# First stage of a perceiver kernel: context loaded in column parts, work moved between engines, film weights multiplied together, keys stacked later

### What does this kernel compute?

```python
xn = layernorm(x)
s = softmax_over_top32(q(xn) @ k(ctx))         # 4 heads; 32 largest scores of each row, the others left out
c = mean_over_heads(s) @ ctx                   # (64, 192) for each batch
ct = gate * (c @ Wv)                           # (64, 256)
scale_in, shift_in = split(ct @ W_film_in + b_film_in)
scale_out, shift_out = split(ct @ W_film_out + b_film_out)
u = norm(xn) * (1 + scale_in) + shift_in
y = s4d(u)                                     # convolution by a kernel made from A, C and dt
xt = xn + y * (1 + scale_out) + shift_out
x = x + norm(xt + mlp(norm(xt)))
```

### Which lines change?

- The transposed context of batch 0 is loaded in two column parts (0 to 1023, the rest), each with its own semaphore; batch 1's comes behind. The bias rows are issued from ScalarE's queue later in its list. Film weights are loaded ahead of the untransposed context.
- TensorE turns Wv and multiplies it with both film weights (`film_weights`), ScalarE copies the products back over the film weights, scaled by the gate, with the biases as one more row; this stands between `mean(0)` and the exponential of the rest of unit 1. The later products `context_values`, `film_rows` and the copy of `ctT` go, as does GpSimd's work on the bias rows.
- The diagonal matrices of row scales are written by ScalarE; the mask products, the angles and the powers' base go to ScalarE and GpSimd.
- Unit 3's probabilities are made from the marker that MATCH_REPLACE8 wrote (one VectorE operation in each of three column groups) in place of a second exponential and a subtraction. `mean` and `gather` go in the same three groups. Five sets of matmuls on ones are added (`warm_tail`).
- The keys of batch 1 are stacked after stage C and no longer before it. C's scratch lies elsewhere, and so C no longer waits for the stacking.
- Several semaphores are merged.

```diff
...
+        GROUPS = (range(0, 5), range(5, 10), range(10, NJ))
+        GROUP_BANK = (4, 5, 4)
+        def mean_at(c):
+            return (c if c < 5 else c - 5) * T
...
+            def warm_tail(n):
+                for _ in range(n):
+                    mm(PS[:, 7, 0:P], ones[:], ones[:], start=True, stop=True)
...
                 for n, (o, js) in enumerate(banks):
+                    if r == 0 and n == 2:
+                        pe.wait_ge(S["ctxT0_in"], 32)
                     mm(o, q0, ctxT[b][:, 0, js], start=True, stop=False)
                     if r == 0 and n == 0:
-                        pe.wait_ge(S["qctx"], 2)
+                        pe.wait_ge(S["head_sb"], head_copied("qctx1"))
                     if n == 0:
                         pe.wait_ge(S[f"bias{b}_in"], 16)
...
-            def context_values(b):
-                bs = slice(b * T, (b + 1) * T)
-                if b == 0:
-                    pe.wait_ge(S["kv_lo"], 13)
-                    pe.wait_ge(S["wB_in"], 16 * 3)
-                pe.wait_ge(S["cx_out"], b + 1)
-                for o in range(2):
-                    os_, at = slice(o * P, (o + 1) * P), o * P + b * T
-                    mm(PS[:, 7, at:at + T], wB["wv0"][:, 0, os_], CX[:, 0, bs], start=True, stop=False)
-                    i_ = mm(PS[:, 7, at:at + T], wB["wv0"][0:CD1, 1, os_], CX[0:CD1, 1, bs], start=False, stop=True)
-                i_.then_inc(S["B_ct_psum"], 1)
-            def film_rows(f):
-                pe.wait_ge(S["made"], MADE["film_rows"])
-                pe.wait_ge(S["lag_raw"], 2)
-                mm(PS[:, FILM_BANK[f], :], ones[0:1, :], row_of[("film_in", "film_out")[f]], start=True, stop=False)
+            def film_weights_turn():
+                pe.wait_ge(S["wB_in"], 16 * 4)
+                pe.wait_ge(S["scores_sb"], 3)
+                for k in range(2):
+                    ks = slice(k * P, (k + 1) * P)
+                    pe.transpose(PS[:, 3, k * CD:k * CD + P], wB["wv0"][:, 0, ks], ident)
+                    i_ = pe.transpose(PS[:, 3, k * CD + P:(k + 1) * CD], wB["wv0"][0:CD1, 1, ks], ident[0:CD1, 0:CD1])
+                i_.then_inc(S["wv_psum"], 1)
...
+            def film_weights():
+                pe.wait_ge(S["wvT"], 1)
+                for f in range(2):
+                    for c, r in enumerate((P, CD1)):
+                        i_ = mm2(PS[0:r, 2 * f + c, :], [wvT[:, k, c * P:c * P + r] for k in range(2)],
+                                 [wB["film"][:, f, k, :] for k in range(2)])
+                i_.then_inc(S["wv_psum"], 1)
 
             score(0)
             score(1)
             score(2)
 
             pe.wait_ge(S["scores_sb"], 2)
-            pe.wait_ge(S["valid_diag"], 1)
-            mm(PS[:, 5, 448:448 + B], ones[32:32 + B, :], small[32:32 + B, 8:8 + B], start=True, stop=True
-               ).then_inc(S["valid_psum"], 1)
             for n in range(9):
                 pe_key(pe, mm, n)
             pe.wait_ge(S["kv_lo"], 7)
-            mean(0)
+            for g in range(len(GROUPS)):
+                mean(0, g)
+            film_weights_turn()
+            film_weights()
+            pe_key(pe, mm, 9)
             score(3)
-            pe_key(pe, mm, 9)
             pe_key(pe, mm, 10)
-            mean(1)
+            for g in range(len(GROUPS)):
+                mean(1, g)
             turn_powers(0)
             pe_key(pe, mm, 11)
             turn_powers(1)
             pe_key(pe, mm, 12)
             pe_key_low(pe, mm, 12)
-            gather(0)
+            for g in range(len(GROUPS)):
+                gather(0, g)
             gathered_turn(0)
+            pe.wait_ge(S["kv_lo"], 13)
+            warm_tail(6)
             turn_powers(2)
             turn_powers(3)
-            mean(2)
+            for g in range(len(GROUPS)):
+                mean(2, g)
             lag_products(0)
             lag_products(1)
-            context_values(0)
+            warm_tail(4)
             kernel_dft(pe, mm, 0)
             kernel_dft(pe, mm, 1)
-            for f in range(2):
-                film_rows(f)
-            mean(3)
-            gather(1)
+            warm_tail(2)
+            mean(3, 0)
+            mean(3, 1)
+            gather(1, 0)
+            mean(3, 2)
+            gather(1, 1)
+            gather(1, 2)
+            warm_tail(2)
             gathered_turn(1)
-            context_values(1)
+            warm_tail(2)
...
+            def exps_tops(r):
+                q = r % 2
+                act.wait_ge(S["tops"], r + 1)
+                nc.scalar.activation(topx[:, q, :], tops[:, q, :], ACT.Exp, bias=rowst[:, q, 0:1],
+                                     accum_out=rowst[:, q, 1:2]).then_inc(S["zsum"], 1)
 
             def exps_rest(r):
                 q = r % 2
                 act.wait_ge(S["topk"], r + 1)
-                nc.scalar.activation(topx[:, q, :], tops[:, q, :], ACT.Exp, bias=rowst[:, q, 0:1],
-                                     accum_out=rowst[:, q, 1:2]).then_inc(S["zsum"], 1)
-                for js in (slice(0, J),) if r < UNITS - 1 else (slice(0, LAST_CUT), slice(LAST_CUT, J)):
-                    nc.scalar.activation(rest[q][:, js], rest[q][:, js], ACT.Exp, bias=rowst[:, q, 0:1]
-                                         ).then_inc(S["exps"], 1)
-            def mean_out(b):
-                act.wait_ge(S["mean_psum"], 4 * b + 3)
-                cp(flat(meanT[:, 0:8, :]), PS[:, 4, :]).then_inc(S["meanT"], 1)
-                act.wait_ge(S["mean_psum"], 4 * b + 4)
-                cp(flat(meanT[:, 8:12, :]), PS[:, 5, 0:4 * T])
-                cp(meanT[0:JL, 12, :], PS[0:JL, 5, 4 * T:5 * T]).then_inc(S["meanT"], 1)
+                nc.scalar.activation(rest[q], rest[q], ACT.Exp, bias=rowst[:, q, 0:1]).then_inc(S["exps"], 1)
+            def rowdiag_out(r):
+                act.wait_ge(S["rowscale"], r + 1)
+                cp(rowdiag[r // 2][r % 2], twice_eye, rowst[:, r % 2, 3:4]).then_inc(S["rowdiag"], 1)
+            def film_weights_out():
+                act.wait_ge(S["wv_psum"], 2)
+                for f in range(2):
+                    cp(wB["film"][:, f, 0, :], PS[:, 2 * f, :], gate[:])
+                    i_ = cp(wB["film"][0:CD1, f, 1, :], PS[0:CD1, 2 * f + 1, :], gate[0:CD1])
+                    i_.then_inc(S["wvf"], 1)
+                cp(wB["film"][CD1:CD1 + 1, :, 1, :], film_bias[CD1:CD1 + 1], gate[CD1:CD1 + 1]).then_inc(S["wvf"], 1)
+            def mean_out(b, g):
+                act.wait_ge(S["mean_psum"], len(GROUPS) * (2 * b + 1) + g + 1)
+                if g < 2:
+                    i_ = cp(flat(meanT[:, 5 * g:5 * g + 5, :]), PS[:, GROUP_BANK[g], 0:5 * T])
+                else:
+                    cp(flat(meanT[:, 10:12, :]), PS[:, GROUP_BANK[g], 5 * T:7 * T])
+                    i_ = cp(meanT[0:JL, 12, :], PS[0:JL, GROUP_BANK[g], 7 * T:8 * T])
+                i_.then_inc(S["meanT"], 1)
...
             copy(0)
+            act.wait_ge(S["angles"], 1)
+            nc.scalar.activation(tm[4], tm[2], ACT.Sin, scale=0.5)
+            nc.scalar.activation(tm[5], tm[3], ACT.Sin).then_inc(S["sines"], 1)
+            nc.scalar.activation(small[:, 60:61], ones[:, 0:1], ACT.Exp)
+            act.wait_ge(S["text_in"], 16)
+            act.wait_ge(S["valid_ratio"], 1)
+            for b in range(B):
+                i_ = cp(qmask[:, b:b + 1], textu8[:, b:b + 1], small[:, 10 + b:11 + b])
+            i_.then_inc(S["qmask"], 1)
             exps_all(0)
...
             act_key(act, 8)
+            act.wait_ge(S["wv_psum"], 1)
+            cp(flat(wvT), PS[:, 3, 0:2 * CD]).then_inc(S["wvT"], 1)
+            exps_tops(1)
+            film_weights_out()
             exps_rest(1)
             act_key(act, 9)
             exps_all(2)
+            rowdiag_out(1)
...
+            for r in range(UNITS):
                 topk(r)
             r = UNITS - 1
             row_scale(r)
             dve.wait_ge(S["exps"], r + 1)
-            v.tensor_tensor(rest[r % 2][:, 0:LAST_CUT], scores[r % 2][:, 0:LAST_CUT], rest[r % 2][:, 0:LAST_CUT], ALU.subtract
-                            ).then_inc(S["probs_last"], 1)
-            dve.wait_ge(S["gains_in"], 16 * 2)
+            dve.wait_ge(S["topk"], r + 1)
+            for g in GROUPS:
+                js = slice(g.start * P, min(g.stop * P, J))
+                v.scalar_tensor_tensor(rest[r % 2][:, js], rest[r % 2][:, js], 0.5 * LOW, scores[r % 2][:, js],
+                                       ALU.is_le, ALU.mult).then_inc(S["probs_last"], 1)
...
+            own.mark(g.tensor_scalar(tm[4], tm[2], 0.0, 0.5, ALU.max, ALU.mult))
+            own.step(g.tensor_scalar(tm[3], tm[2], 0.0, 0.5, ALU.min, ALU.mult))
+            own.step(g.tensor_tensor(tm[3], tm[3], tm[4], ALU.subtract))
+            g.tensor_scalar(tm[3], tm[3], float(np.pi / 2), None, ALU.add).then_inc(S["angles"], 1)
+            pool.wait_ge(S["growth"], 1)
+            w = wsq[0]
+            own.mark(g.tensor_scalar(tm[6], tm[1], 1.0, None, ALU.add))
```

(136 more changed lines are left out.)

197 lines of the change are left out of this document (100 added, 97 removed).

### Where does the old version spend its time?

How to read it: one execution, slowest core, us unless ns; L and a number is a source line. 1 busy time by engine, 2 the same in 40 slices (tenths; PEclk the granted TensorE clock), 3 DMA queues, 4 the chain that set the end, 5 groups by cost and what they waited for, 6 DMA issues and landing times.

```text
span 310.2 us, 6389 instructions; the slowest of 8 cores (302.7 to 310.2 us)
## 1 busy us (share of the span) xinstructions
PE 276.2 (89%) x2691; PEld 201.0 (65%) x2691; DVE 179.5 (58%) x369; ACT 128.0 (41%) x248; POOL 76.0 (25%) x123
## 2 busy tenths in 40 slices
PE   8599999895999999989899895999999989698894
PEld 7244546564987468777688672566667669457693
DVE  4869999999980150427265359768882321671102
ACT  4146392866342045333421142355558323554030
POOL 3669878799170000100000402000000000000000
PEclk9789999999899799999999999599999998767667
DMA  7999000005507977984020496000000070000000
GB/s 183 239 335 323 14 0 0 3 0 164 183 0 273 190 138 142 231 329 163 0 102 2 162 368 141 0 4 5 3 4 4 2 268 6 0 0 2 0 0 17
DMA packets 11591, 31.04 MB, mean 100 GB/s; under 512 B 3653, under 2 KB 7753, under 8 KB 10539
## 3 DMA queue, kind: packets, MB, share of 16 engines
q1 hardware_dynamic: 11268, 30.37, 34.0%
q10 hardware_dynamic: 296, 0.28, 0.3%
HBM read 25.38 MB, written 0.13 MB: 82 GB/s over the span
## 4 chain that ended last, share of the span: by engine, by line
PE 55%; DVE 19%; POOL 8%; issue 6%; ACT 6%; DMA 3%; SPq 1%; POOLq 0%; DVEq 0%; ACTq 0%
DVE z_region L896 5%; DVE z_region L893 5%; PE PS L1467 4%; DVE keys_region L1672 4%; PE PS L2006 4%; PE PS L2007 4%; PE PS L1494 4%; PE PS L1515 3%; DMA z_region<-in_ctxT 3%; PE PS L503 2%; PE PS L504 2%; PE PS L598 2%; PE PS L1778 2%; ACT z_region L344 2%; ACT keys_region L344 2%
## 5 line engine op out<-in xcount | busy, mean ns | idle before, releaser
L410 POOL TENSOR_TENSOR bn<-bn,mhalf 128x1 f32<-128x1 f32 x10 | 5.5, 553 | 178.3 <-DVE bn L360 178.3
L1672 DVE TENSOR_REDUCE keys_region<-PS 128x1 f32<-128x401 f32 (+1 forms) x64 | 34.0, 571 | 9.3 <-PE PS L1467 8.7
L344 ACT ACTIVATE z_region<-PS 80x512 f32<-80x512 f32 (+9 forms) x42 | 23.9, 603 | 32.7 <-PE PS L2007 7.0
L1623 ACT ACTIVATE keys_region<-PS 124x1024 f32<-124x1024 f32 (+1 forms) x28 | 26.5, 964 | 20.1 <-PE PS L1494 19.9
L893 DVE MAX8 z_region<-z_region 128x8 f32<-128x1601 f32 x16 | 29.2, 1826 | 2.7 <-ACT z_region L344 2.4
L344 ACT ACTIVATE keys_region<-PS 128x400 bf16<-128x400 f32 (+8 forms) x48 | 21.2, 482 | 19.9 <-PE PS L457 11.5
L896 DVE MATCH_REPLACE8 z_region<-z_region 128x1601 f32<-128x1601 f32 x16 | 29.0, 1811 | 0.0
L344 ACT ACTIVATE values_region<-PS 124x256 f32<-124x256 f32 (+2 forms) x28 | 11.9, 429 | 33.0 <-PE PS L504 27.9
L1467 PE MATMUL PS<-z_region,keys_region 97*64 97x400 bf16 (+1 forms) x128 | 21.3, 377 | 1.6 <-DVE keys_region L1672 0.7
L359 DVE BATCH_NORM_STATS2 bn<-PS 128x6 f32<-128x256 f32 x6 | 2.6, 432 | 34.3 <-PE PS L1894 9.4
L1494 PE MATMUL PS<-keys_region,z_region 100*64 100x128 bf16 (+2 forms) x416 | 18.2, 234 | 1.3 <-ACT keys_region L344 1.2
(11 more groups left out here) (360 smaller groups left out, 554.2 us busy)
## 6 DMA issues: line engine op xcount, KB each, us to landing
z_region<-keys_region SPq DMA_DIRECT2D x24, 200.1 KB, 5.3
w_region<-in_wD SPq DMA_DIRECT2D x1, 4008.0 KB, 17.6
w_region<-in_wF SPq DMA_DIRECT2D x1, 3072.0 KB, 10.6
z_region<-in_ctx SPq DMA_DIRECT2D x2, 1152.0 KB
w_region<-in_wB SPq DMA_DIRECT2D x1, 2048.0 KB, 7.5
values_region<-in_wG SPq DMA_DIRECT2D x1, 2048.0 KB, 8.7
w_region<-in_wB SPq DMA_DIRECT2D x1, 1792.0 KB
z_region<-in_ctxT SPq DMA_DIRECT2D x2, 800.5 KB, 9.7
```

Of the source, the lines that this page charges most:

```text
L344: return nc.scalar.activation(o, i, ACT.Copy, scale=scale)
L1623: nc.scalar.activation(eP[g % RING][0:r, 0:n, :], PS[0:r, 2 * (g % 2):2 * (g % 2) + n, :], ACT.Exp).then_inc(S["E_p"], 1)
L1672: v.tensor_reduce(emx[s % 2][:, n // len(PIECES), n % len(PIECES):n % len(PIECES) + 1], PS[:, piece_bank(s, n), 0:js[1] - js[0]], AXX, ALU ...
```

### How long did it take before?

| what | before |
|---|---|
| time, median of 2 runs | 313.91 us (311.95 to 315.87) |
| profiled execution: time, span of its slowest core | 311.77 us, 310.2 us |
| busy in the span: TensorE, VectorE, ScalarE, GpSimd | 276.2, 179.5, 128.0, 76.0 us |
| first matmul of unit 0's scores, last work of stage A | 12.4 us, 103.1 us |
| mean granted TensorE clock, 12.3 to 21.3 us and 21.3 to 75.8 us | 0.66 and 1.00 |
| MAX8 and MATCH_REPLACE8 of 1601 columns | 16 each, 1826 and 1811 ns |
| GpSimd on the rows of film biases (L1025, L1026) | 0.67 and 1.55 us |

### Did it help?

The kernel now needs 1.7% more time.

The kernel became slower. The median is 322.67 us (11 runs, 317.87 to 344.96) against 313.99 us before (10 runs), and the ratio of the times is 1.0169 with a 95% interval of 1.0101 to 1.0237, which is about 5.3 us of 314. Some executions of any of these kernels take some per cent longer at a lower clock; they lift the medians and are left out of every ratio.

What follows compares the result with a forecast made beforehand. Until about 103 us VectorE's top-k, GpSimd's powers and TensorE's program order were taken to bound the kernel. Minus 4.5 us against plus 1 to 4, about minus 2.5 off a run nearer 312, gave 309.5 us, range 303 to 316.

Steps and rivals of the forecast that it cites:

- GpSimd's powers late by 1 to 4 us: Stage A: GpSimd's powers come 1 to 4 us late behind its next subtraction, and VectorE's last unit waits for the mean.
- The start, 2 to 4 us earlier: Unit 0's scores: split context load brings them about 2 us forward, less half-pace matmul time; 2 to 4 us in all.
- The exponential of unit 1 ends at 60 to 63 us: ScalarE, behind 7 us of film matmuls and 3 us of copies: ends near 60 to 63 us, before 56.5.
- Behind the kernel transform 4.5 us less: After the kernel transform: bias products, context values and film product time go; with grouping and warming, minus 4.5 us.
- Stacking: Stage C's wait for the stacking of keys hid mostly behind fills; removing it gives at most 1 us.
- The way to the other side, 317 us: Strongest slower case: low early clock, film weights holding unit 1, and late stacking in stage E give 317 us.
- its first two steps: Of the 317 us case: the early clock stays low, and the film weights hold unit 1 the full 5 us.
- its third: Of the 317 us case: the stacking arrives late in stage E.

### Why was the prediction wrong?

The forecast was 309.5 us, 2.5 us faster, in a range of 303 to 316. The measured median is 322.67 us, and the ratio 1.0169 (1.0101 to 1.0237).

**The step that failed.** The prediction let GpSimd, which makes the powers of the state-space kernel, be late only through the exponential of unit 1's rest. It had no term for the two sines that GpSimd needs: they were moved behind ScalarE's copy of the first scores. It forecast 2.5 us less, the ratio gives 5.3 us more, and the late sines cost 8.0 us at the end of stage A.

**The main cause.** On the slowest core GpSimd waits 6 us for the sines and its first subtraction ends at 48.9 instead of 43.2 us. ScalarE's next copy of scores waits for it, and TensorE idles for 2.6 us. Behind that TensorE is granted 0.57 of its clock (0.57 to 0.71 over the cores) for 16 us, which hold the mean of unit 0 and the new film work, the multiplication of Wv into the film weights (ScalarE's film copies take its results out). With the sines alone put back the kernel took 0.9999 (0.9904 to 1.0093) of the time before, and the end of stage A (where the product of the gathered context with the film weights starts) came 8.0 us earlier (105.9 instead of 113.9 us). With only the idle time filled with matmuls it came 5.5 us earlier, of which 0.5 is an earlier start. So this move, with the film work behind it in TensorE's list, accounts for the measured loss, and the clock is most of it.

The film work has its share: left out alone, it brought the end of stage A 11.9 us earlier, and without it the late sines cost 4.5 us. But the prediction had a term for it (GpSimd's powers late by 1 to 4 us, too little), and for the sines it had none. With the sines put back, the interval of the ratio is 3.0 us less to 2.9 us more than before, so the forecast of 2.5 us less is neither borne out nor refuted for the rest of the change.

**Why there is no gain either.** The film work takes 8.4 us of the first stage even at full clock (105.9 us at the end of stage A with it, 97.5 without, the sines first in both), and what it takes away later, with the grouping, is 4.7 us. With the sines put back and the film work left out as well, the kernel took 0.9766 (0.9603 to 0.9928) of the time before: the rest of the change does gain. Left out there is the multiplication itself, so this is a bound and no version of the kernel.

Point by point:

- *The start, 2 to 4 us earlier: wrong, 0.* VectorE started unit 0 at 22.9 us (median) against 22.4. The first context part let TensorE start at 10.6 to 12.1 us (12.4 before), but its second matmul needs the row of mask biases. That row's transfer, issued at 7.6 instead of 5.5 us, took 7.19 us on the slowest core; TensorE waited 0.5 to 2.5 us for it, and on seven of eight cores it ran at half pace behind that (on three of them the matmul before it, behind the wait for the context, was already slow: 1.52 to 2.04 us against 1.10). The prediction priced the load that was split and not the small one that was moved.
- *GpSimd's later base (the first power, made from the sines): put at nothing.* The order "copy, then sines" was in the diff, and the trace before had the number: GpSimd had gone on at 19.8 us and the first scores were copied at 21.9. Its powers started at 28.0 us; with the sines alone put back they started at 22.0 on most cores. So about 6 of the 8.2 us are the place of the sines, and about 2 the base's arithmetic, which was moved from VectorE to GpSimd and used up most of the 2.64 us that GpSimd had to spare ahead of its first subtraction.
- *The exponential of unit 1 ends at 60 to 63 us: right in kind, too small by 11.6 us at least.* It ended at 74.6 us. The prices were fair (film matmuls 0.9 us each, copies 3.5 us), but the start it counted on did not come, the mean began 2.7 us later than before (medians, 50.8 against 48.1 us), behind GpSimd, and the lowered clock added 2.7 us in the mean and 3.5 in the turn and the film matmuls.
- *GpSimd's powers late by 1 to 4 us: wrong in size, and not what counted.* The subtraction ended at 77.7 us instead of 61.8 with the bias rows. With the exponential put ahead of the film copies GpSimd lost its wait of 16 us for it, and the kernel stayed at 1.0229 (1.0052 to 1.0405). What counted was TensorE's list, with VectorE's last unit behind it. TensorE was busy for 15.5 of the 16 us from 40 to 56 us before the change; moved behind the mean of unit 1, the same film work gave 1.0322 (1.0138 to 1.0507), with TensorE and VectorE then waiting for its copies and for what stands behind them on ScalarE.
- *Behind the kernel transform 4.5 us less: right.* On the slowest core of each run, from the end of the transform to the end of the film product it was 16.1 us (92.39 to 108.48) and is 11.4 us (107.80 to 119.21): 4.7 us less.
- *Stacking: right that it matters little.* Stages C and D took the same within 0.6 us, and stage E's first scores came 7.6 us behind stage D (7.9 before).
- *The way to the other side, 317 us: its first two steps came in kind* (low early clock, film weights holding unit 1, for 18 us and not 5) and its third, the late stacking, did not. It had no term for the clock falling a second time.

The Trainium skill, "PSUM — Partial Sum Buffer", section "Engine vs sequencer instructions", says that the queues of ScalarE, VectorE and GpSimd are strictly first in, first out. GpSimd's first wait comes from such a list, and the trace agrees: the angles were ready at 17.3 us and the sines ran at 23.3, since the copy of the scores stood ahead of them in ScalarE's list.

### What carries over to other kernels?

When work is moved between in-order engines, look first at what it now stands behind: two sines of 0.3 us each, placed behind a copy, cost 8 us of the stage here. Price new work on an engine by the room in its list in that stage, and look whether an idle stretch ahead of it halves the clock under it; filling an idle time of 2.6 us brought the end of the stage 5.5 us forward here. A long wait in the profile (GpSimd's 16 us) is worth nothing until the engine behind it is shown to be waited for.

### What did the runs show of the hardware?

The 6.4 KB row of mask biases, copied from one place of the on-chip memory to another while the context was being loaded, took 7.19 us on core 4 and 6.07 us on core 5. Core 5 is the only one that kept its clock there. Chain of waits, then timeline of TensorE, on core 5 of the changed kernel:

```profile
6.45 6.07 DMA z_region<-z_region
```
```profile
10.60 1.10 PE L618 MATMUL PS<-z_region 128*128 128x512 f32 x2 [1.64 <-DMA z_region<-in_ctxT]
12.66 1.10 PE L623 MATMUL PS<-z_region 65*128 65x512 f32 x2 [0.96 <-DMA z_region<-z_region]
13.59 1.02 PE L618 MATMUL PS<-z_region 128*128 128x512 f32 x2
```

Its waits of 1.64 and 0.96 us left the pace full; core 4's, of 1.69 and 2.03 us, were followed by half pace. Core 5 started unit 0 at 18.3 us where the other cores started at 21.8 to 23.7. It is also the core with the shortest span, 307.8 us. No run here moved the bias row back alone, so that the head start would then come on all cores is argued and not shown.
